# Copying the last columns of all groups' states on VectorE instead of sharing the copies with GpSimd

## What was changed

In the first half of a sequence VectorE now copies the last columns of GpSimd's groups too, right behind the group's second recurrence and before whatever it does next; it waits there for its own recurrences to have ended, as it does before its copies of its own groups. GpSimd makes no copy and waits for VectorE's, in place of its own, before the product that overwrites `h_buf`. One semaphore counts all copies.

```diff
-        g_keep = sem("states_kept_pool")
-        v_keep = sem("states_kept_dve")
+        v_keep = sem("states_kept")
...
         def wait_kept(eng, ch, e, g):
 
-            in_chunk = sum(len(q) for q in POOL_GROUPS)
-            mine = sum(len(q) for q in POOL_GROUPS[:e]) + sum(q <= g for q in POOL_GROUPS[e])
-            if g in POOL_GROUPS[e]:
-                eng.wait_ge(g_keep, ch.pair * in_chunk + mine)
-            else:
-                eng.wait_ge(v_keep, ch.pair * (ET * NG - in_chunk) + (e * NG + g + 1 - mine))
+            eng.wait_ge(v_keep, ch.pair * (ET * NG) + (e * NG + g + 1))
...
             def c_product(ch, e, g):
                 pool.wait_ge(v_scan, ch.at(ET * N, e * N + (g + 1) * GN))
                 if ch.half == 0:
-                    apart(pool)
-                    nc.gpsimd.tensor_copy(state[:, e, g * GN:(g + 1) * GN], h_buf[:, g % RING, :, CH - 1]
-                                          ).then_inc(g_keep, 1)
                     wait_kept(pool, ch, e, g)
...
+            def keep_states(ch, e, g):
+                dve.wait_ge(v_scan, ch.at(ET * N, e * N + (g + 1) * GN))
+                V.tensor_copy(state[:, e, g * GN:(g + 1) * GN], h_buf[:, g % RING, :, CH - 1]).then_inc(v_keep, 1)
+
...
                     if g not in POOL_GROUPS[e]:
                         c_product(now, e, g)
+                    elif now.half == 0:
+                        keep_states(now, e, g)
                     if e + 1 < ET and g == DT_OF_UNIT[2]:
                         finish_dt(now, e + 1)
```

## The computation

```python
dA = jnp.exp(dts[..., None] * A[None, None])
dBu = dts[..., None] * Bm[:, :, None, :] * hs_ble[..., None]

def step(state, inp):
    a, bu, c = inp
    state = a * state + bu
    y = jnp.einsum('ben,bn->be', state.astype(dtype), c)
    return (state, y)
_, ys = lax.scan(step, init, (dA, dBu, Cm))      # over the tokens, transposed
y = (scan_out + hidden * D[None, :, None]) * jax.nn.silu(gate)
return jnp.einsum('bel,eh->blh', y, W_out)
```

## The kernel as it stood

| | |
|---|---|
| time, median of 3 runs | 2999.64 us (2998.81 to 2999.66) |
| the profiled execution: its time, its span | 3001.9 us, 3000.3 us |
| busy over the span: PE, DVE, ACT, POOL | 89%, 72%, 49%, 73% |
| granted TensorE clock, mean | 0.959 |
| POOL `state<-h_buf` L461 | 128 copies, 175/188/220 ns (min/median/max) |
| DVE `state<-a_p` L963 | 128 copies, 142/158/161 ns |

### One profiled run, no edit

How to read it: one execution, slowest core, us unless ns; L and a number is a source line. 1 busy time by engine, 2 the same in 40 slices (tenths; PEclk the granted TensorE clock), 3 DMA queues, 4 the chain that set the end, 5 groups by cost and what they waited for, 6 DMA issues and landing times. The chain is left out here.

```text
span 3000.3 us, 27384 instructions
## 1 busy us (share of the span) xinstructions
PE 2660.9 (89%) x6576; PEld 1192.3 (40%) x6576; DVE 2174.8 (72%) x2767; ACT 1460.6 (49%) x2543; POOL 2185.0 (73%) x1270
## 2 busy tenths in 40 slices
PE   7578988989997899899789988988769999999998
PEld 3233333333333333333333333333224445765443
DVE  2398888978978897898889889899824551223666
ACT  3346654765665476567557655655422111221433
POOL 0499988989988898999889899999913661001764
PEclk9799999999998999999999999999889999999999
DMA  3422411131131113112211311210035433887542
GB/s 118 159 97 85 183 39 50 39 131 50 46 113 52 46 43 134 39 50 100 68 50 40 137 38 51 92 64 32 7 137 186 149 122 114 268 267 241 176 127 85
DMA packets 130502, 301.76 MB, mean 101 GB/s; under 512 B 22848, under 2 KB 23104, under 8 KB 125856
## 3 DMA queue, kind: packets, MB, share of 16 engines
q1 hardware_dynamic: 96928, 243.61, 24.5%
q0 software_dynamic: 25088, 39.59, 3.8%
q10 hardware_dynamic: 8320, 16.78, 1.5%
HBM read 243.05 MB, written 101.19 MB: 115 GB/s over the span
## 5 line engine op out<-in xcount | busy, mean ns | idle before, releaser
L453 POOL TENSOR_TENSOR h_buf<-dtu,b_bc 128x1024 f32<-128x1024 f32 x512 | 1196.7, 2360 | 13.6 <-POOL dtu L443 7.5
L810 PE MATMUL y_p<-h_buf,ident 128*128 128x512 f32 x2048 | 1007.0, 625 | 98.5 <-POOL h_buf L466 93.9
L635 ACT ACTIVATE a_p<-dts,par 128x512 f32<-128x512 f32 x1024 | 662.9, 681 | 706.9 <-DVE h_buf L967 503.3
L466 POOL TENSOR_TENSOR h_buf<-h_buf,c_bc 128x1024 f32<-128x1024 f32 x256 | 603.6, 2358 | 81.4 <-DVE h_buf L956 71.2
L810 PEld LDWEIGHTS y_p<-h_buf,ident 128*128 128x128 f32 x2048 | 398.8, 200 | 640.0 <-issue 454.2
L956 DVE TENSOR_TENSOR_SCAN a_p<-a_p,state,h_buf 128x512 f32<-128x512 f32 x256 | 314.3, 1273 | 45.1 <-ACT a_p L635 36.9
L956 DVE TENSOR_TENSOR_SCAN h_buf<-a_p,state,h_buf 128x512 f32<-128x512 f32 x256 | 311.7, 1266 | 35.0 <-POOL h_buf L453 13.9
L956 DVE TENSOR_TENSOR_SCAN a_p<-a_p,h_buf 128x512 f32<-128x512 f32 x256 | 299.1, 1214 | 46.8 <-ACT a_p L635 41.6
L967 DVE TENSOR_TENSOR h_buf<-a_p,c_bc 128x1024 f32<-128x1024 f32 x256 | 311.7, 1218 | 3.3
L956 DVE TENSOR_TENSOR_SCAN h_buf<-a_p,h_buf 128x512 f32<-128x512 f32 x256 | 295.9, 1204 | 22.8 <-POOL h_buf L453 15.1
L750 PE MATMUL hid_p<-xnt,wp 128*128 128x512 f32 x512 | 255.5, 626 | 59.2 <-DVE edge L930 33.0
(11 more groups left out here) (166 smaller groups left out, 3044.5 us busy)
## 6 DMA issues: line engine op xcount, KB each, us to landing
b_bc<-bc_scratch SPq DMA_DIRECT2D x64, 512.0 KB, 7.1
c_bc<-bc_scratch SPq DMA_DIRECT2D x64, 512.0 KB, 6.5
we<-in_wexp SPq DMA_DIRECT2D x32, 1024.0 KB, 7.0
wp<-in_wpack SPq DMA_DIRECT2D x66, 256.0 KB, 2.7
wg<-in_wgate SPq DMA_DIRECT2D x64, 256.0 KB, 2.7
xe_scratch<-xft ACTq DMA_DIRECT2D x8, 2048.0 KB, 7.8
xe<-xe_scratch SPq DMA_DIRECT2D x32, 512.0 KB, 3.8
ye_scratch<-yo POOLq DMA_DIRECT2D x32, 512.0 KB, 7.3
```

The source lines that it names most:

```text
L453: nc.gpsimd.tensor_tensor(h_buf[:, g % RING], dtu[:, e % 2, :].unsqueeze(1).to_broadcast((P, GN, CH)), b_bc[:, g * GN:(g + 1) * GN, :], AL ...
L466: nc.gpsimd.tensor_tensor(h_buf[:, g % RING], h_buf[:, g % RING], c_bc[:, g * GN:(g + 1) * GN, :], ALU.mult).then_inc(g_cp, 1)
L635: nc.scalar.activation(bank_of(g, k), dts[:, e % 2, :], ACT.Exp, scale=a_neg[:, e, n:n + 1]).then_inc(a_exp, 1)
L810: mm = nc.tensor.matmul(y_p[:], ident[:], h_buf[:, g % RING, k, :], start=False, stop=(g == NG - 1 and k == GN - 1))
```

## Measured

The kernel now needs 1.4% more time.

The kernel after takes 3039.69 us (median of 4 runs, 3038.45 to 3043.98) against 2999.22 us (4 runs) for the kernel before: a ratio of 1.0139, 95% interval 1.0121 to 1.0156, so 40 us slower and past the range's upper end of 3020 us. The profiled execution spans 3038.1 us at a mean granted TensorE clock of 0.957 (before 0.959).

What follows compares the result with a forecast made beforehand. VectorE was taken to bound the later first-half chunks and GpSimd the first. 15 us of added copies less 5 us of GpSimd's relief gave +10 us on 2999.22 us: 3009 us, range 2997 to 3020 us.

Steps and rivals of the forecast that it cites:

- the price of one copy, 0.24 us: On VectorE in the first-half chunks: each added copy behind a pair of recurrences costs at most 0.26 us, taken as 0.24.
- the absorption: In the three later first-half chunks, ScalarE's late decays hide 2.4 of 7.7 us a chunk of VectorE's added copies.
- Which engine leads: VectorE sets the pace in the later first-half chunks; GpSimd leads in the first, busy 234.5 us against VectorE's 213.5.
- GpSimd's relief: GpSimd loses 8.6 us of copies a chunk; only the first chunk gains, 5 us; in the later three they lie beside the path.
- 15 - 5 = 10 us: 15 us lost to VectorE's copies in three later first-half chunks, less 5 us gained in the first: +10 us.
- the added instructions' term: VectorE's added copies cost about 5 us in each of the three later first-half chunks, 15 us.
- The strongest rival named: GpSimd's order paces all four first-half chunks; three quarters of 4 x 8.6 us return, about 2974 us; chance of faster 0.12.

## Looking back

### Why the prediction was wrong

**The main cause.** The forecast was 10 us slower, 3009 us; the kernel took 3039.69 us, 40 us more than before. VectorE's added copy goes from SBUF to SBUF, and such a copy stood until the instruction that GpSimd was running had ended. 58 of 128 copies were held, up to 2.39 us, and together they took 82.6 us in place of 22. With a one-element reduction in the copy's place, moving the same values at the same point with the same waits, all 128 took 0.154 to 0.157 us and the kernel 3006.83 us, 1.0033 of the kernel before, in place of 1.0139: the holding costs 1.06%, about 32 of the 40 us (by the intervals of the two ratios, some 6 us more or less). A kernel in which GpSimd kept its copies and VectorE made an unneeded copy of unrelated SBUF data, waited for by nobody, took 1.0145 of the kernel before, with copies of up to 2.25 us again, so neither the data nor GpSimd's new wait makes the loss.

The timeline of the kernel after shows it in two rows, one of each engine (start us, duration us):

```profile
861.10 4.67 POOL L447 TENSOR_TENSOR h_buf<-dtu,b_bc 128x1024 f32<-128x1024 f32 x2
```

```profile
864.56 1.24 DVE L953 COPY state<-h_buf 128x2 f32<-128x2 f32 x1
```

GpSimd's pair of instructions ends at 865.77 us, the copy at 865.80. The Trainium skill, page "SBUF — State Buffer", section "Who interferes with whom", has VectorE and GpSimd share one pair of SBUF ports under an exclusive lock: a VectorE copy that runs in a mode with two ports waits for a GpSimd instruction that began first, to its end, while a reduction never takes that pair on trn2. The traces agree on both: all 58 held copies end 0.02 to 0.03 us behind GpSimd's instruction, and the reductions take at most 0.157 us, though 81 of 128 ran wholly inside one. By the Trainium skill, page "VectorE: DVE Perf Modes", section "What auto-detection actually checks", that mode needs source and destination in SBUF. The trace agrees here too: the copies from PSUM at line 958, and of the same size, stayed at 0.163 us or less, though 103 of 128 ran wholly inside a GpSimd instruction.

**Step that failed: the price of one copy, 0.24 us.** The prediction read it from VectorE's copies of its own groups. Those read `a_p` in PSUM; the added ones read `h_buf` in SBUF, which the diff says in plain words. Same operation, size and engine, but another memory: the added copies lasted 0.65 us on the mean in place of 0.16. The range's upper end of 3020 us left no room for it.

**The same price, unheld.** The prediction called 0.26 us the most that one copy could cost, the difference of 2.46 us for a pair of recurrences with a copy behind it and 2.20 us for a pair alone, and took 0.24. Where nothing waits, a pair alone advances VectorE by 2.25 us (700.74 to 702.99 in the kernel with the reductions); the 2.20 was 4.55 us for two pairs written to SBUF less 2.35 us for a pair written to PSUM. With the reduction behind it, a pair that starts at 698.18 has the next recurrence start at 700.74, 2.56 us later, so the price there is 0.31 us, above the stated most. That holds for the second to fourth sequences: wherever nothing else was waited for, the recurrence behind the reduction began 0.18 to 0.19 us after the reduction's start (51 of 51). In the first sequence it was 0.08 us (19 of 19, one of them from 252.54 to 252.61 us), as for the product with `c_bc` everywhere, and the price 0.20 us. The first sequence's half is written out, with fixed wait values; the other three run in a loop over the sequences, whose wait values are worked out from the loop's counter. Whether that is the 0.1 us was not tried. An estimate of the raw price of all 128 is then 69 x 0.31 + 59 x 0.20 = 33 us, as a recurrence of the second to fourth sequences follows 69 of them. It came out as 13 us, the difference between the kernel with the reductions and one with no such instruction on either engine, and that includes whatever GpSimd's wait for the reductions costs. So the absorption was larger than forecast, too (31 us raw, 15 left).

**Which engine leads, and GpSimd's relief.** The prediction put GpSimd's relief at 5 us, in the first chunk alone. Leaving its 128 copies out with nothing in their place gave 3.6 us (0 to 7), of 35 us that they take with their gaps. So these copies lay mostly beside the path, as the waits had said. That the first chunk alone gains is not shown: without them the four first halves changed by -2.9, -3.0, +0.9 and +1.8 us in the profiled executions. The forecast of 15 - 5 = 10 us for the change without the holding stands against 0.33%, 10 us, measured with the reduction; that the sum agrees owes something to two errors of opposite sign in the added instructions' term.

**Where the rest of the held time went.** VectorE was busy 84.3 us longer, and the time rose by 40. Its idle time before the recurrences of the first halves fell from 46.8 + 22.8 to 28.4 + 12.3 us, 29 us less, and before the gated outputs, where it waits for TensorE, from 62.0 to 44.5 us, 17.5 us less: 84.3 - 28.9 - 17.5 = 37.9 us, the growth of the profiled span. An engine that is later needs to wait less for ScalarE and TensorE. That is the kind of absorption that the prediction counted where ScalarE is late with a unit's decays.

**The strongest rival named.** It was on the other side, a gain of 25 us by GpSimd's relief, and the relief measured 3.6 us. The cause that decided was not among the rivals.

### What to carry to other kernels

Before a small SBUF-to-SBUF copy goes to VectorE, look at what GpSimd runs at that point: the price is not the copy's 0.17 us but the rest of GpSimd's instruction, here up to 2.4 us. Take the price of an added instruction from a row with the same memories on both sides, not only the same operation and size. If the copy must sit there, an instruction form that was seen not to be held (here a reduction over one element) brought back about 32 of the 40 us, but it did not make the move a gain, as relieving GpSimd was worth only 3.6 us.

### What the runs showed of the hardware

- A copy of 2 elements a partition from SBUF to SBUF on VectorE was held in 58 of 128 cases, up to 2.39 us, ending 0.02 to 0.03 us behind a GpSimd instruction. The longest began in the same hundredth of a microsecond as GpSimd's next instruction (both at 698.84 us) and was held for all of it. GpSimd's own copies of that size, in the kernel before, stayed at 0.22 us or less.
- The recurrences, which read one operand from PSUM and one from SBUF, took 1.20 to 1.22 us on the mean in the first halves in every kernel; in the kernel after 207 of these 512 ran wholly inside a GpSimd instruction, and none took over 1.24 us.
- Behind the short reduction a recurrence began 0.08 us after the reduction's start in the first sequence and 0.18 to 0.19 us in the other three, whose code is a loop; the product with `c_bc` began 0.08 us after its copy's start in all four. Why was not tried.
